# A two-layer attention kernel: the fold and the first natural scores moved ahead of later projections, and two step orders changed

**Profiler page.** The page is one execution under the profiler, slowest core; times in us unless marked ns, Lnnn a source line. Parts: engine busy times, 40 slices in busy tenths (PEclk is TensorE's granted clock), DMA queues, the critical chain, the costliest instruction groups (busy, mean ns, idle before and its releaser), DMA issues.

```text
span 69.8 us, 1381 instructions; the slowest of 8 cores (69.0 to 69.8 us)
## 1 busy us (share of the span) xinstructions
PE 64.4 (92%) x476; PEld 59.8 (86%) x476; DVE 43.1 (62%) x103; ACT 39.2 (56%) x85; POOL 8.0 (11%) x18
## 2 busy tenths in 40 slices
PE   3993999989999999999999999998999999999950
PEld 3962798969989999999998998987899999999940
DVE  0008688997977607991289658912976869957050
ACT  0805576591532486745884859399456836655400
POOL 6704430890000000000000000000000000000000
PEclk9999999999999999999999999999999999999999
DMA  0935380000000000000000000000000000022202
GB/s 1 160 48 169 63 342 8 0 0 9 0 0 0 0 0 0 0 0 9 5 5 0 0 0 0 0 9 0 0 0 0 0 0 9 0 75 75 75 0 75
DMA packets 1812, 1.99 MB, mean 29 GB/s; under 512 B 205, under 2 KB 1678, under 8 KB 1806
## 3 DMA queue, kind: packets, MB, share of 16 engines
q1 hardware_dynamic: 1584, 1.77, 9.1%
q10 hardware_dynamic: 222, 0.14, 1.1%
HBM read 1.38 MB, written 0.52 MB: 27 GB/s over the span
## 4 chain that ended last, share of the span: by engine, by line
PE 77%; DVE 8%; DMA 7%; ACT 2%; issue 1%; SPq 1%
PE acc L440 37%; PE nat L376 11%; DMA x_sb<-x_dram 7%; PE st L415 5%; PE st L411 5%; PE st L413 5%; PE post L440 2%; PE post L459 2%; DVE first_max L637 2%; PE post L387 2%; DVE theta L608 2%; PE nat L387 2%; PE post L451 1%; PE acc L328 1%; DVE phi L608 1%; PE post L468 1%
## 5 line engine op out<-in xcount | busy, mean ns | idle before, releaser
L534 ACT ACTIVATE probs<-st 128x512 f32<-128x512 f32 x32 | 19.0, 599 | 12.9 <-PE st L413 7.6
L637 DVE TENSOR_REDUCE part_max<-nat 128x1 f32<-128x512 f32 x28 | 18.6, 687 | 3.2 <-PE nat L376 2.8
L440 PE MATMUL acc<-g_val,probs 128*128 128x129 f32 x128 | 17.0, 275 | 0.1
L440 PEld LDWEIGHTS acc<-g_val,probs 128*128 128x128 f32 x128 | 16.1, 191 | 0.7 <-issue 0.2
L440 PE MATMUL acc<-v_val,probs 128*128 128x129 f32 x112 | 15.3, 275 | 0.0
L440 PEld LDWEIGHTS acc<-v_val,probs 128*128 128x128 f32 x112 | 14.2, 191 | 0.4
L411 PE MATMUL st<-theta,phi 128*128 128x256 f32 x32 | 8.9, 300 | 0.0
L413 PE MATMUL st<-theta_max,phi_one 65*128 65x256 f32 x30 | 7.8, 283 | 0.0
L415 PE MATMUL st<-q,k 128*128 128x256 f32 x32 | 7.4, 312 | 0.0
L376 PE MATMUL nat<-k,q 128*128 128x512 f32 x16 | 6.6, 446 | 0.0
L376 PE MATMUL nat<-phi_one,theta_max 65*128 65x512 f32 x14 | 6.1, 457 | 0.2 <-DVE part_max L637 0.2
(11 more groups left out here) (91 smaller groups left out, 84.0 us busy)
## 6 DMA issues: line engine op xcount, KB each, us to landing
x_sb<-x_dram SPq DMA_DIRECT2D x4, 128.0 KB, 4.9
xt<-x_turned_dram SPq DMA_DIRECT2D x1, 512.0 KB, 3.7
out_dram<-res SPq DMA_DIRECT2D x3, 128.0 KB, 1.8
w_late<-late_dram SPq DMA_DIRECT2D x1, 192.0 KB, 3.8
out_dram<-res SPq DMA_DIRECT2D x2, 64.0 KB, 1.6
w_first<-w_dram ACTq DMA_DIRECT2D x1, 68.0 KB, 2.9
w_value<-value_dram ACTq DMA_DIRECT2D x1, 65.0 KB
```

Source lines behind the costliest of these rows:

```text
L440: last = mm(sums_of(n, c), probs[t, u][:, i, chunk(c)], value[:, 2 * u + i, :], start=clears, stop=u == units[-1] and i == 1, skip_group_c ...
L534: run(probs[t, u][:, :, :], st[n % 2][:, :].rearrange("p (m n) -> p m n", m=2), ACT.Exp).then_inc(probs_ready, 1)
L637: vec.reduce_max(to, nat[NAT_RING["nat", n]][:, :], AX.X, negate=negate).then_inc(part_max_ready, 1)
```

**Timings so far.**

| what | before |
|---|---|
| median time, 2 runs | 72.92 us (72.88 to 72.97) |
| time of the profiled execution | 71.55 us |
| span of the profiled execution, slowest core | 69.8 us |
| TensorE matmul busy (PE) | 64.4 us, 92% of the span |
| VectorE busy (DVE) | 43.1 us, 62% |
| ScalarE busy (ACT) | 39.2 us, 56% |
| PE busy from 0 to 8.3 us | 6.06 us |
| PE busy from 8.3 to 14.5 us | 6.20 us |
| PE busy from 43.2 to 51.3 us | 7.87 us of 8.10 |
| granted TensorE clock, all stretches | 1.00 |

**Reference program.**

```python
xf = x.reshape(b, c, n)                      # b=8, c=128, n=1024
phi   = einsum('dc,bcn->bdn', w_phi, xf) + b_phi        # d=64
theta = einsum('dc,bcn->bnd', w_theta, xf) + b_theta
g     = einsum('dc,bcn->bnd', w_g, xf) + b_g
attn  = softmax(einsum('bnd,bdm->bnm', theta, phi), axis=-1)
y     = einsum('bnm,bmd->bnd', attn, g)
x1    = einsum('cd,bnd->bcn', w_mask, y) + b_mask + x

def conv_block(x, w1, b1, w2, b2):           # 128 -> 16 -> 16
    return w2 @ relu(w1 @ x + b1) + b2
q = conv_block(x1, w1a, b1a, w1b, b1b)
k = conv_block(x1, w2a, b2a, w2b, b2b)
S = softmax(einsum('bcn,bcm->bnm', q, k), axis=-1)
out = x1 + einsum('bcm,bnm->bcn', x1, S)
```

**Patch.**

1. The load of w_value goes from ScalarE's queue to SyncE's, between the first and the second quarter of x, and waits for a new memset by VectorE that zeroes rows 64 to 127 of the tile. The tile grows from 65 to 128 rows; the fold contracts over all 128.
2. `projection` now takes one quarter of x at a time. On TensorE the fold and the natural scores of the first unit stand ahead of quarter 1, and the spread of the first maximum ahead of quarter 3.
3. On ScalarE the copies of the fold and the placing of the first maximum stand ahead of the work on quarter 1's projection. On VectorE the first maxima come before `phi_low(0)`, and `phi_low(1)` moves behind `combine_first`.
4. Early in `STEPS` some nat steps are exchanged with g or values steps, and the copy of the third g piece follows exp (0, 1).
5. Around block 3's turn: st (5, 0) goes ahead of turn 3, k 3 and q 3 go behind values (5, 0), k 2 and q 2 change places, values (5, 1) and (6, 0) go ahead of the nat steps, and one more negmax joins the nat ring.

```diff
--- before.py
+++ after.py
@@ -46,12 +46,12 @@
 STEPS = [
-    ("st", 0, 0), ("g", 0), "nat", "nat", ("g", 1), ("values", 0, 0), ("negmax", 0, 1), "nat", "nat", ("g", 2),
+    ("st", 0, 0), ("g", 0), "nat", ("g", 1), "nat", ("values", 0, 0), ("negmax", 0, 1), "nat", "nat", ("g", 2),
     ("st", 0, 1),
-    ("st", 0, 2), "nat", ("values", 0, 1), "nat",
+    ("st", 0, 2), ("values", 0, 1), "nat", "nat",
     ("st", 0, 3), ("values", 0, 2), ("combine", 1, 0), ("negmax", 1, 0), "nat", ("values", 0, 3),
     ("st", 1, 0), "nat",
-    ("st", 1, 1), ("values", 1, 0), "nat",
+    ("st", 1, 1), "nat", ("values", 1, 0),
     ("st", 1, 2), ("turn", 0), "nat", ("combine", 2, 0), ("values", 1, 1),
     ("st", 1, 3), ("negmax", 2, 0), ("conv", 0), ("values", 1, 2), "nat",
     ("st", 2, 0), ("values", 1, 3), ("k", 0), ("q", 0), "nat",
@@ -61,13 +61,13 @@
     ("st", 3, 0), ("values", 2, 3), ("k", 1), ("q", 1),
     ("st", 3, 1), ("values", 3, 0), "nat", ("turn", 2), "nat", ("combine", 4, 0),
     ("st", 3, 2), "nat", ("conv", 2), ("values", 3, 1), ("negmax", 4, 0),
-    ("st", 3, 3), "nat", ("combine", 5, 0), ("values", 3, 2), ("k", 2), ("q", 2),
+    ("st", 3, 3), "nat", ("combine", 5, 0), ("values", 3, 2), ("q", 2), ("k", 2),
     ("st", 4, 0), ("negmax", 5, 0), ("values", 3, 3),
-    ("st", 4, 1), "nat", "nat", ("combine", 6, 0), ("turn", 3), ("values", 4, 0),
-    ("st", 5, 0), ("conv", 3), ("values", 4, 1), ("negmax", 6, 0),
-    ("st", 5, 1), ("k", 3), ("q", 3), ("values", 5, 0),
-    ("st", 6, 0), "nat", "nat", ("combine", 4, 1), ("values", 5, 1),
-    ("st", 6, 1), "nat", ("values", 6, 0), ("negmax", 4, 1), "nat", ("combine", 5, 1), ("values", 6, 1),
+    ("st", 4, 1), "nat", "nat", ("combine", 6, 0), ("st", 5, 0), ("turn", 3), ("values", 4, 0),
+    ("conv", 3), ("negmax", 6, 0), ("values", 4, 1),
+    ("st", 5, 1), ("values", 5, 0), ("k", 3), ("q", 3),
+    ("st", 6, 0), ("values", 5, 1), "nat", "nat", ("combine", 4, 1),
+    ("st", 6, 1), ("values", 6, 0), "nat", "nat", ("negmax", 4, 1), ("combine", 5, 1), ("values", 6, 1),
     ("st", 4, 2), "nat", "nat", ("combine", 6, 1),
     ("st", 4, 3), ("negmax", 5, 1), ("values", 4, 2), "nat",
     ("st", 5, 2), ("values", 4, 3), "nat", ("negmax", 6, 1),
@@ -89,6 +89,9 @@
 STEPS = [(step,) if isinstance(step, str) else step for step in STEPS]
 STEPS = [part for step in STEPS for part in [step] + [(name, *step[1:]) for name in FOLLOWERS.get(step[0], [])]]
+STEPS.remove(("g_copied", 2))
+STEPS.insert(STEPS.index(("exp", 0, 1)) + 1, ("g_copied", 2))
+
 def order(name):
@@ -105,7 +108,7 @@
 def in_nat(step):
-    return step[0] == "nat" or step[0] == "negmax" and step[1:] in RUNS[2:RUN[6, 0]]
+    return step[0] == "nat" or step[0] == "negmax" and step[1:] in RUNS[2:RUN[6, 0] + 1]
 def in_post(step):
@@ -113,7 +116,7 @@
 NAT_RING = banks(*(("nat", n) for n in range(FIRST_UNITS)), *filter(in_nat, STEPS))
-POST_RING = banks(("negmax", 0, 0), ("fold",), *filter(in_post, STEPS))
+POST_RING = banks(("fold",), ("negmax", 0, 0), *filter(in_post, STEPS))
 def run_of(t, u):
@@ -146,7 +149,7 @@
             return ctx.enter_context(nc.semaphore(name))
         w_first = sb("w_first", [P, FIRST_COLS])
-        w_value = sb("w_value", [VALUE_ROWS, VALUE_COLS])
+        w_value = sb("w_value", [P, VALUE_COLS])
         w_late = sb("w_late", [P, LATE_COLS])
         w_qk = sb("w_qk", [P, 2 * P], f32r)
         w_gm = sb("w_gm", [P, P])
@@ -194,6 +197,7 @@
         value_loaded = sem("value_loaded")
         late_loaded = sem("late_loaded")
         warm_ready = sem("warm_ready")
+        value_zeroed = sem("value_zeroed")
         ident_zeroed = sem("ident_zeroed")
         ident_ready = sem("ident_ready")
         rows_ready = sem("rows_ready")
@@ -296,6 +300,9 @@
         def _(sp):
             for n in range(QUARTERS):
                 sp.dma_start(x_sb[:, quart(n)], x[:, quart(n)]).then_inc(x_loaded[n], 16)
+                if n == 0:
+                    sp.wait_ge(value_zeroed, 1)
+                    sp.dma_start(w_value[:VALUE_ROWS, :], value_weights).then_inc(value_loaded, 16)
             for n in range(QUARTERS):
                 sp.wait_ge(x_loaded[n], 16)
             sp.dma_start(xt[:, :, :], x_turned.rearrange("p (m c) -> p m c", c=P)).then_inc(xt_loaded, 16)
@@ -320,14 +327,14 @@
                     pe.wait_ge(semaphore, value)
                 left[:] = given_up
-            def projection(p):
-
-                first, last = PIECES[p].start // QUART, PIECES[p].stop // QUART - 1
-                for n in range(first, last + 1):
-                    pe.wait_ge(x_loaded[n], 16)
-                    done = mm(proj(p)[:, (n - first) * QUART:(n - first + 1) * QUART], w_first[:, :W_FIRST], x_sb[:, quart(n)],
-                              start=True, stop=True)
-                done.then_inc(made["proj"], 1)
+            def projection(n):
+
+                p = piece_of(n)
+                start = n * QUART - PIECES[p].start
+                pe.wait_ge(x_loaded[n], 16)
+                done = mm(proj(p)[:, start:start + QUART], w_first[:, :W_FIRST], x_sb[:, quart(n)], start=True, stop=True)
+                if (n + 1) * QUART == PIECES[p].stop:
+                    done.then_inc(made["proj"], 1)
             def fold():
@@ -335,7 +342,7 @@
                 pe.wait_ge(value_loaded, 16)
                 take(post_left[ring], (fold_ready, 1), (mask_bias_ready, 1))
                 mm(post[ring][:, 0:P], w_value[:, W_G:W_G + P], w_value[:, W_MASK:W_MASK + P], start=True, stop=True)
-                mm(post[ring][:, P:2 * P], bias(B_G, slice(0, VALUE_ROWS)).to_broadcast([VALUE_ROWS, P]),
+                mm(post[ring][:, P:2 * P], bias(B_G).to_broadcast([P, P]),
                    w_value[:, W_MASK:W_MASK + P], start=True, stop=True).then_inc(made["fold"], 1)
             def g_values(p):
@@ -480,14 +487,15 @@
                 mm(nat[0][:, 0:P], warm[:, :], warm[:, :], start=True, stop=True)
             pe.wait_ge(first_loaded, 16)
             projection(0)
-            projection(1)
+            fold()
             pe.wait_ge(rows_ready, 2)
             nat_of_unit(0)
+            projection(1)
             projection(2)
             pe.wait_ge(ident_ready, 1)
             spread_negmax(0, 0)
+            projection(3)
             nat_of_unit(1)
-            fold()
             pe.wait_ge(ones_ready, 2)
             for name, *of in STEPS:
                 if name in part:
@@ -579,16 +587,15 @@
             part = {"exp": exponentials, "close": close, "place": place_negmax, "copy_x1": copy_x1, "hid": hidden,
                     "k_hi": keys, "q_hi": queries, "g_copied": g_copied}
             act.dma_start(w_first[:, :], first_weights).then_inc(first_loaded, 16)
-            act.dma_start(w_value[:, :], value_weights).then_inc(value_loaded, 16)
             act.wait_ge(warm_ready, 1)
             run(probs[0, 0][:, 0, 0:1], warm[:, 0:1], ACT.Exp)
             act.wait_ge(first_loaded, 16)
             theta_high(0)
             phi_high(0)
+            folded()
             phi_with_one(1)
+            place_negmax(0, 0)
             theta_high(1)
-            place_negmax(0, 0)
-            folded()
             for name, *of in STEPS:
                 if name in part:
                     part[name](*of)
@@ -732,19 +739,20 @@
             part = {"max": maxima, "combine": combine, "close": close, "result": result, "hid_lo": hidden, "k_lo": keys, "q_lo": queries}
             vec.memset(warm[:, :], 0.0).then_inc(warm_ready, 1)
+            vec.memset(w_value[CI:, :], 0.0).then_inc(value_zeroed, 1)
             dve.wait_ge(first_loaded, 16)
             phi_with_one(0)
             theta_low(0)
+            maxima_of_unit(0)
             phi_low(0)
-            maxima_of_unit(0)
             phi_with_one(2)
             maxima_of_unit(1)
-            phi_low(1)
             for name, *of in STEPS:
                 if name in part:
                     part[name](*of)
                 if (name, *of) == ("max", FIRST_UNITS + 1):
                     combine_first()
+                    phi_low(1)
                     theta_low(1)
                     phi_low(2)
                     theta_low(2)
```

**Estimate beforehand.** TensorE was taken to bound the kernel, busy for 64.4 of 69.8 us. About 0.4 us at the front and 0.35 us in the middle summed to about 0.75 us, 72.92 to 72.2 us, range 71.4 to 73.1 us.

**Outcome.** Change in run time: -1.1%.

The changed kernel took 0.9888 of the time of the kernel before (95% interval 0.9866 to 0.9910): 1.1% less, or 0.8 us. Its median over 11 runs is 70.61 us, that of the kernel before over 10 runs 72.25 us. The ratio is the figure to use: it leaves out slow runs, which five of the ten of the kernel before were, at 72.87 to 73.04 us against 71.27 to 71.64 for the other five, and none of the changed kernel's, all between 70.49 and 70.89 us.

What follows compares the result with a forecast made beforehand.

Steps and rivals of the forecast that it cites:

- the front: Start of the kernel, where TensorE waits for the second quarter of x: 0.68 - 0.45 + 0.15, about 0.4 us gained.
- the middle: Around k 3: values (5, 0) and st (5, 0) put between should remove wait and unhidden weight load, 0.35 us gained.
- the 0.23 us of idle time ahead of k 3: TensorE's wait for the low part of hid ahead of k 3, expected to go: 0.23 us.
- 0.15 us for the load behind it: Weight load behind the wait ahead of k 3, not hidden, expected to go: about 0.15 us by the step's 0.39 us.
- 0.68 us lifted into the wait for x: At the front, first unit's natural scores and two fold matmuls moved into TensorE's wait for x's second quarter: 0.68 us gained.
- the first scores: Natural scores of the first unit, lifted into TensorE's wait for the second quarter of x: 0.24 us gained.
- VectorE's longer chain: phi_low(1), 0.49 us, joins the chain of maxima, combine and low parts; earlier first maxima and nat step return most.
- Later transfers: w_value's load ahead of three quarters of x in SyncE's queue: second quarter later by about one issue, 0.45 us lost.
- The 0.23 us wait of the nat step at 15.22 us: TensorE's wait at the end of VectorE's chain; reordered nat and values steps may take away its 0.23 us.

Runs made afterwards that it cites:

- The front alone: The changed kernel with the step order from st (2, 0) on as in the kernel before: ratio 0.9978 (0.9961 to 0.9996) to the kernel before, 0.16 us.

**Why the total was right and its parts were not.**

**The main cause of the gain** is the order around block 3's keys and queries. Before, k 3 stood directly behind st (5, 1) and waited for the low part of hid. With the fold and the front as before and only the later order changed, TensorE went from st (4, 1) to st (4, 2) in 9.82 us, in place of 10.52, exactly as in the full change (9.81). Three exchanges do it: value units of 0.89 us each set ahead of k 3, ahead of the nat steps that need k 3, and ahead of the next pair. With these three alone the stretch took 9.87 us.

**The total (0.75 us forecast, 0.8 measured)** came out right by luck, because two errors cancelled: the front was counted as 0.4 us and brought 0.16, the middle was counted as 0.35 and brought 0.71 by the trace (0.56 by the time of the kernel with the later order alone, 0.9922 of before, interval 0.9888 to 0.9956). The forecast of 72.2 us was counted from 72.92 us; the measured ratio makes 72.1 us of that. The changed kernel's own median, 70.61 us, lies below the forecast range of 71.4 to 73.1 us, because the 72.92 us at the start of the sum were the median of two runs only, and five of ten later runs of the same kernel took 71.27 to 71.64 us.

**The middle: right mechanism, term mis-sized.** The prediction took the 0.23 us of idle time ahead of k 3 and 0.15 us for the load behind it. The stretch st (5, 1) to st (6, 1) shrank from 3.90 to 3.24 us, 0.66 us. The idle time in the profile starts only when the last matmul's modelled end is past. But while TensorE flows, these matmuls start 0.12 us apart although each lasts 0.28 to 0.36 us; a stall exposes what was overlapped. In the chain before, k 3 and q 3 took 0.39 and 0.26 us behind the stall, 0.12 us each after it was gone: 0.41 us that no idle column shows, and with the 0.23 us of idle time nearly the whole 0.66. The Trainium skill, "Perfetto Trace Analysis", section "Identifying the Most-Contended Engine", states that matmul busy time is no good measure of how near to its limit TensorE is, because its instructions are pipelined. The trace agrees: busy time rose from 64.4 to 65.2 us while the span fell by 0.8.

**The middle: one exchange is not enough.** The prediction treated the wait as removed by putting a value unit and st (5, 0) in front of k 3. But st (5, 0) stands ahead of conv 3, which makes the input of k 3, in both kernels; its move, the exchange of k 2 and q 2 and the one more negmax in the nat ring together make up the 0.06 us that the three exchanges leave. With the value unit in front of k 3 alone the wait went to the nat steps, 0.79 us, and the kernel took 1.0013 of before. With the second it went to the nat bank, 0.44 us, and the kernel took 0.9967. Only the third let the time through. Here the prediction was right about the whole change without having looked at what follows k 3.

**The front: 0.68 us lifted into the wait for x was the step that failed.** The front alone gives 0.9978 (0.9961 to 0.9996), 0.16 us in place of 0.4. Of its three lifted steps the fold gained about what was counted, the first scores nothing on most cores, and VectorE's chain took the gain back. By position the cores stand at st (4, 1) only 0.03 us earlier on the mean; that the slowest core gains more, and so the metric 0.16 us, fits core 7, but is not shown.

- The wait for x was read off one core. Quarter 1 landed at 6.40 us on core 7 of the kernel before, and its second projection began at 6.44 us; on the other seven it landed at 4.08 to 4.72 us and the projection began between 4.79 and 5.27 us. The first natural scores, priced at 0.24 us, waited there for VectorE's copy of the first projection and not for x: they start at 6.01 to 6.05 us on three cores of the kernel before and at 6.01 to 6.02 us on five of the changed kernel. On core 7 alone, the slowest of its execution in both, they came clearly earlier, at 6.32 us in place of 6.79. The metric follows the slowest core, but which core gets its data late need not be the same the next time.
- The fold was priced at 0.44 us. With the fold alone put back, st (0, 1) stood 7.68 us behind the first natural scores, with it lifted 7.33 us on the mean: about 0.35 us. Early its two products took up to 0.43 us each, not 0.22, but they did so in a wait and moved nothing.
- VectorE's longer chain, from the first maxima to the low parts of quarter 1's projection (phi_low(1), theta_low(1)), was named and priced at about nothing. From st (0, 0) to st (0, 1) it was 4.62 us before, 4.89 us in the changed kernel and 5.05 us with the fold put back, on every core. phi_low(1) stands in that chain now with 0.49 us, and the small subtraction `own` takes 0.48 us in place of 0.16. theta_low(1) ends at 13.42 us in place of 12.88 on core 7, and st (0, 1), which needs it, starts 0.35 us later, at 13.77; on core 0, where theta_low(1) ends at 12.96, it starts at 13.32, the same distance behind. That the sum of these is what holds st (0, 1) is read from the traces; no run took phi_low(1) out of the chain.

**Later transfers: a cost that did not show.** The issue of quarter 1 moved by 0.69 us, more than the 0.45 counted, as SyncE also waits for the memset. Over the cores, quarter 1 landed at 5.22 us on the mean in place of 4.62. On core 7 TensorE did not wait for it, since the fold and the first scores were in front; its cost was not measured by itself.

**The 0.23 us wait of the nat step at 15.22 us** went away, as forecast, but the steps behind it gained hardly anything: st (0, 1) to st (4, 1) took 28.97 us before and 28.92 after.

**What to carry to other kernels.**

Measure a stall by positions, not by idle time: take the same step in both kernels and compare how far it lies from a fixed one; a wait of 0.23 us in the idle column was worth 0.66 us here. When an operation is moved away from a wait, look at its consumers before moving it: each has to move by as much, or the wait reappears there. Before filling a wait at the start of a kernel, look at it on every core, and ask which of several waits ends last there. When a run is to price a step at the start, compare distances from a step that the edit does not move, as the start itself differed by 1 us between cores here.

**What the hardware showed that was not expected.**

**TensorE's pace early on.** It is at matmuls from 1.05 us. On core 7 of the changed kernel the fold's products take 0.43 us each in the chain at 5.57 us; on core 4 of the same execution the timeline has them at half that already at 4.55 us:

```profile
4.55 0.38 PE L344 MATMUL post<-w_value 128*128 128x128 f32 x2
4.77 0.39 PE L345 MATMUL post<-w_value,w_first 128*128 128x128 f32 x2
```

The granted clock is shown as 1.00, the 2.4 GHz level, in both places, so its column does not tell the two paces apart. In the kernel before three of eight cores (0, 4, 6) were at the fast pace by 4.8 us; those reached st (0, 0) at 8.36 to 8.38 us, the others at 8.67 to 9.16. The Trainium skill, "TensorE: Matmul & The Clock Gate", section "What's actually happening", states that the array starts at 1.2 GHz and goes to 2.4 GHz once it has been busy, at a point that varies from run to run. The factor of two and the spread over cores agree; the switch itself is in no row here.

The slower pace can last, and then it costs more than all else here. With the fold put back, core 5 was still at it at 10 us, and reached st (0, 0) at 10.54 us and its end 1.8 us behind core 0, again with a granted clock of 1.00 in the column:

```profile
9.99 0.57 PE L344 MATMUL post<-w_value 128*128 128x128 f32 x2
```

In the four executions of that kernel 7 of 32 core spans were of 70.5 us or more; in the twelve of the changed kernel none of 96 was above 69.1 us. With the fold put back TensorE idles for 0.75 us ahead of the first natural scores, on core 0 as on core 5, and with it lifted the fold fills most of that time. That this is why no core kept the slower pace is suggested by these counts and not shown: the two kernels were not run side by side.

**VectorE beside GpSimd.** `own`, a subtraction of 2 elements a partition, took 0.48 us at 11.91 us and ended at 12.39, as GpSimd's cast of theta (11.77, 0.61 us) ended at 12.38. Before the change it came ahead of that cast and took 0.16 us:

```profile
12.21 0.16 DVE L659 TENSOR_TENSOR own<-negmax,first_max 128x2 f32<-128x2 f32 x1
```

```profile
12.38 0.61 POOL L771 CAST theta<-theta_max 64x512 fp32r<-64x512 f32 x1 [2.67 <-ACT theta_max L501]
```

So a change of order elsewhere cost 0.32 us in VectorE's chain, and 0.31 us on core 0. The Trainium skill, "SBUF — State Buffer", section "Who interferes with whom", states that a VectorE instruction with two inputs in SBUF contends with a GpSimd instruction that reads SBUF, and that this contention is an exclusive lock. The two ends at 12.39 and 12.38 us agree with that; no run isolated it.
